# Sampling one round ahead in a windowed attention kernel: four sample buffers, eight index buffers, gathers four groups ahead

## The diff under test

Four sample buffers G replace two, eight index buffers replace four, and gathers run up to four groups ahead. VectorE makes the samples and the summed values of group w+1 in round w, behind the division of group w-2; those of group 0 are made before the first round. TensorE then sums the keys of group w at the head of round w, ahead of the product with the values, and ScalarE masks them ahead of the exponentials. The negated maximum is written by the reduction itself in place of a reduction and a multiply.

```diff
-IS = 4
+IS = 8
+GB = 4
-AHEAD = 2
+AHEAD = 4
...
-        self.G = [m.sb(f"G{i}", [P, GATHERS, CORNERS, 2 * HD]) for i in range(2)]
+        self.G = [m.sb(f"G{i}", [P, GATHERS, CORNERS, 2 * HD]) for i in range(GB)]
...
# gpsimd
-            pace.upto(n - 1)
+            pace.upto(n - 3)
...
-            pool.wait_ge(self.samples_used, n - 1)
+            if n >= GB:
+                pool.wait_ge(self.samples_used, n - GB + 1)
...
-            pace.upto(n - .5)
+            pace.upto(n - 2.5)
...
# scalar: behind the copy PT, ahead of the exponentials
+            if w < NGROUP:
+                act.wait_ge(self.ktps_ready, w + 1)
+                if w:
+                    act.wait_ge(self.dots_ready, w)
+                for h in range(HEADS):
+                    last = act.activation(self.KM[:, :, h, :], self.kt_ps.rearrange("p (w k) -> p w k", w=GP), ACT.Copy, scale=headmask[:, h:h + 1])
+                last.then_inc(self.km_ready, 1)
+                if (w + 1) % WGR == 0 and w + 1 < NGROUP:
+                    weights(w + 1)
...
# tensor: behind the transposes of E, ahead of the product with the values
+            if w < NGROUP:
+                pe.wait_ge(self.samples_used, w + 1)
+                if w:
+                    pe.wait_ge(self.km_ready, w)
+                for p in range(2):
+                    for corner in range(CORNERS):
+                        mm = pe.matmul(self.kt_ps[:, p * P:(p + 1) * P], self.M[:, corner, 0, p * 2 * HEADS:(p + 1) * 2 * HEADS, :].rearrange("p n d -> p (n d)"), ident[:, :],
+                                       start=corner == 0, stop=corner == CORNERS - 1)
+                mm.then_inc(self.ktps_ready, 1)
...
# vector
+        def samples(w):
+            k, place = w // NGR, w % NGR
+            if w % WGR == 0:
+                dve.wait_ge(self.weights_ready, w // WGR + 1)
+            dve.wait_ge(self.gathered[place], pos["gathered"] + (k + 1) * (16 * GATHERS))
+            if w:
+                dve.wait_ge(self.km_ready, w)
+                dve.wait_ge(self.kv_ready, w)
...
+        def values(w):
+            dve.wait_ge(self.samples_used, w + 1)
+            dve.tensor_tensor(M[:, 0:2, 1, :, :], M[:, 0:2, 1, :, :], M[:, 2:4, 1, :, :], ALU.add).then_inc(self.summed, 1)
+            dve.wait_ge(self.summed, w + 1)
+            if w >= VS:
+                dve.wait_ge(self.o_ready, w - VS + 1)
...
+        samples(0)
+        values(0)
...
-                dve.tensor_reduce(self.mx[:, :], S[:, :, :, :, :].rearrange("p b h a k -> p (b h a) k"), AX.X, ALU.max).then_inc(self.max_ready, 1)
-                dve.wait_ge(self.max_ready, u + 1)
-                dve.tensor_scalar(self.mx[:, :], self.mx[:, :], -1.0, None, ALU.mult).then_inc(self.s_ready, 1)
+                dve.tensor_reduce(self.mx[:, :], S[:, :, :, :, :].rearrange("p b h a k -> p (b h a) k"), AX.X, ALU.max, negate=True).then_inc(self.s_ready, 1)
...
# vector, behind the division of group v
+            pace.upto(n + .25)
+            if w + 1 < NGROUP:
+                samples(w + 1)
+                pace.upto(n + .375)
+                values(w + 1)
```

More of the change, by code:

```diff
@@ L1240, in __init__ @@
         (self.samples_used, self.summed, self.kv_ready, self.q_ready, self.qm_ready, self.ktps_ready, self.km_ready, self.dots_ready, self.dots_used,
-         self.max_ready, self.s_ready, self.e_ready, self.ptps_ready, self.pt_ready, self.o_ready, self.rec_ready, self.att_ready, self.atps_ready,
+         self.s_ready, self.e_ready, self.ptps_ready, self.pt_ready, self.o_ready, self.rec_ready, self.att_ready, self.atps_ready,
          self.at_ready, self.y_ready, self.y_used, self.x1_ready, self.wqs_ready, self.qb_summed, self.qb_ready, self.weights_ready) = (m.sem(n) for n in (
              "samples_used", "summed", "kv_ready", "q_ready", "qm_ready", "ktps_ready", "km_ready", "dots_ready", "dots_used",
-             "max_ready", "s_ready", "e_ready", "ptps_ready", "pt_ready", "o_ready", "rec_ready", "att_ready", "atps_ready",
+             "s_ready", "e_ready", "ptps_ready", "pt_ready", "o_ready", "rec_ready", "att_ready", "atps_ready",
              "at_ready", "y_ready", "y_used", "x1_ready", "wqs_ready", "qb_summed", "qb_ready", "weights_ready"))
@@ L1293, in gather @@
             entries = self.table[slot][i % HEADS].rearrange("(a n) e -> a (n e)", a=1)
-            pool.indirect_dma_start(self.G[n % 2][:, i, :, :].rearrange("p a c -> p (a c)"), None, entries,
+            pool.indirect_dma_start(self.G[n % GB][:, i, :, :].rearrange("p a c -> p (a c)"), None, entries,
                                     bass.IndirectOffsetOnAxis(ap=self.idxg[n % IS][:, i:i + 1], axis=1)).then_inc(self.gathered[n % NGR], 16)
@@ L1347, in scalar @@
                     if i and i % GP == 0:
-                        pace.upto(n + (.15, .2, .25)[i // GP - 1])
+                        pace.upto(n + (.2, .275, .35)[i // GP - 1])
                     p, h, p2 = i // (2 * HEADS), i // 2 % HEADS, i % 2
@@ L1351, in scalar @@
                 last.then_inc(self.e_ready, 1)
[L1352 to L1360, removed]
+            pace.upto(n + .45)
             if v >= 0:
@@ L1406, in tensor @@
                 mm.then_inc(self.o_ready, 1)
[L1407 to L1414, removed]
             pace.upto(n + .375)
@@ L1420, in tensor @@
                 mm.then_inc(self.atps_ready, 1)
-            pace.upto(n + .5)
             if w < NGROUP:
@@ L1449, in vector @@
         dve.tensor_scalar(self.qb[:, :], self.kt_ps[:, 0:1], c["bqs"][:, 0:1], HD ** -0.5, ALU.add, ALU.mult).then_inc(self.qb_ready, 1)
+        def samples(w):
[6 more added lines that the diff above has]
+                dve.wait_ge(self.kv_ready, w)
+            weights = self.w_ps[:, w % WGR * GATHERS * CORNERS:(w % WGR + 1) * GATHERS * CORNERS]
+            dve.tensor_tensor(M[:, :, :, :, :].rearrange("p a s n d -> p n a s d"), self.G[w % GB][:, :, :, :].rearrange("p n a (s d) -> p n a s d", s=2),
+                              weights.rearrange("p (n a s d) -> p n a s d", a=CORNERS, s=1, d=1).broadcast_to([P, GATHERS, CORNERS, 2, HD]), ALU.mult).then_inc(self.samples_used, 1)
+        def values(w):
[4 more added lines that the diff above has]
+                dve.wait_ge(self.o_ready, w - VS + 1)
+            for p2 in range(2):
+                r = slice(p2 * Q, (p2 + 1) * Q)
+                last = dve.tensor_tensor(self.vals[w % VS][r, p2, :, 0:HD], M[r, 0, 1, :, :], M[r, 1, 1, :, :], ALU.add)
+            last.then_inc(self.kv_ready, 1)
+        samples(0)
+        values(0)
         for n in range(NGROUP + 2):
```

## The program it belongs to

```python
# layer 0, per image; 4 heads of 16 channels, windows of 8 x 8 pixels
coords = base + wc * sc + off                 # sampling positions, one set per window and head
q, k, v = split(qkv(gn(x)))
k_sel = grid_sample_zeros(k, grid)            # 4 corners, each times its weight, summed
v_sel = grid_sample_zeros(v, grid)
dots = einsum('wnqd,wnkd->wnqk', q, kw) * SCALE + bias
out = einsum('wnqk,wnkd->wnqd', softmax(dots), vw)
x = x + proj(out)
# then x + conv3x3(quantize(gn(x))), x + dct_quantize(gn(x)), x + strip_layer(gn(x))
```

## Baseline

| | |
|---|---|
| median of 3 runs | 23714.31 us (23696.41 to 23762.98) |
| profiled execution | 23738.91 us, span 23736.2 us |
| PE busy | 18208.9 us (77%) |
| DVE busy | 14956.2 us (63%) |
| ACT busy | 11352.8 us (48%) |
| POOL busy | 16067.0 us (68%) |
| first and last pass begin (first write of the scaled query weights) | 493.9 us and 19888.0 us into the span |
| GpSimd idle at one change of pass, after its last gather | 13.75 us, then 23.13 us before the next gather (until at_M), which starts at 11527.33 us |
| POOL busy in 22600 to 23000 us | 0.00 us |

### Its profile

The page is one execution under the profiler, slowest core; times in us unless marked ns, Lnnn a source line. Parts: engine busy times, 40 slices in busy tenths (PEclk is TensorE's granted clock), DMA queues, the critical chain, the costliest instruction groups (busy, mean ns, idle before and its releaser), DMA issues. The chain is left out here.

```text
span 23736.2 us, 316691 instructions
## 1 busy us (share of the span) xinstructions
PE 18208.9 (77%) x109200; PEld 14920.8 (63%) x109200; DVE 14956.2 (63%) x25771; ACT 11352.8 (48%) x29174; POOL 16067.0 (68%) x16420
## 2 busy tenths in 40 slices
PE   4666567798778977788777987779777887668878
PEld 2455446677566765676656775667656766557756
DVE  6655567655775567755776557765677555565563
ACT  1345545544455544554445444555445544544442
POOL 1777777776777667777677776777677767777700
PEclk7777778899888988899888998889888998879999
DMA  8246354866648764686647676486655865435767
GB/s 217 73 119 186 111 144 118 226 196 200 157 128 245 210 173 129 177 237 199 178 127 211 210 209 155 127 228 208 187 135 150 249 197 156 122 106 170 210 187 229
DMA packets 3006534, 4150.76 MB, mean 175 GB/s; under 512 B 553328, under 2 KB 2516848, under 8 KB 2869744
## 3 DMA queue, kind: packets, MB, share of 16 engines
q1 hardware_dynamic: 2472624, 3053.45, 44.8%
q0 software_dynamic: 524288, 1074.79, 16.1%
q10 hardware_dynamic: 8000, 2.06, 0.1%
HBM read 2707.29 MB, written 1421.34 MB: 174 GB/s over the span
## 5 line engine op out<-in xcount | busy, mean ns | idle before, releaser
L1294 POOL DMA_INDIRECT at_G<-table,at_idxg x16384 | 15968.5, 975 | 6318.5 <-issue 4854.2
L1350 ACT ACTIVATE at_E<-at_S,at_mx 128x64 f32<-128x64 f32 x16384 | 4055.3, 334 | 1258.0 <-DVE at_mx L1465 1228.7
L1412 PE MATMUL kc_attention<-kc_ident,at_M 128*128 128x128 f32 x16384 | 2923.4, 352 | 1844.4 <-DVE at_M L1473 1842.7
L1412 PEld LDWEIGHTS kc_attention<-kc_ident,at_M 128*128 128x128 f32 x16384 | 2735.4, 260 | 2035.1 <-DVE at_M L1473 1920.3
L1500 DVE SCALAR_TENSOR_TENSOR at_x<-kc_attention,kc_pb,at_x 128x256 f32<-128x256 f32 x1024 | 495.5, 484 | 5280.5 <-PE kc_attention L1435 5061.7
L1404 PE MATMUL kc_attention<-at_vals,at_PT 128*128 128x68 f32 x16384 | 2321.0, 301 | 848.0 <-DVE at_S L1457 471.9
L1356 ACT ACTIVATE at_KM<-kc_attention,kc_headmask 128x256 f32<-128x256 f32 x4096 | 1600.0, 473 | 2782.6 <-PE kc_attention L1412 2781.6
L1473 DVE TENSOR_TENSOR at_M<-at_G,kc_attention 128x2048 f32<-128x2048 f32 x1024 | 2335.7, 2281 | 920.4 <-DMA at_G<-table,at_idxg 848.0
L1404 PEld LDWEIGHTS kc_attention<-at_vals,at_PT 128*128 128x128 f32 x16384 | 2231.4, 217 | 1034.2 <-ACT at_PT L1340 530.8
L1427 PE MATMUL kc_attention<-at_KM,at_Qm 128*128 128x256 f32 x8192 | 2306.8, 432 | 326.3 <-ACT at_KM L1356 324.2
L1322 ACT ACTIVATE at_Qm<-kc_attention,at_qb 64x256 f32<-64x256 f32 x2048 | 957.9, 468 | 2945.7 <-PE kc_attention L1377 2927.2
(11 more groups left out here) (239 smaller groups left out, 27919.4 us busy)
## 6 DMA issues: line engine op xcount, KB each, us to landing
table<-tb_T SPq DMA_DIRECT2D x1984, 256.0 KB, 5.5
pl_mt<-pool_matrices SPq DMA_DIRECT2D x512, 596.0 KB
at_G<-table,at_idxg POOLq DMA_INDIRECT x16384
cv_xr<-x_padded SPq DMA_DIRECT2D x256, 640.0 KB
st_x<-in_x SPq DMA_DIRECT2D x256, 512.0 KB, 9.8
tb_x<-in_x SPq DMA_DIRECT2D x256, 512.0 KB, 6.9
at_x<-in_x SPq DMA_DIRECT2D x256, 512.0 KB
x_padded<-at_x SPq DMA_DIRECT2D x256, 512.0 KB
```

The lines of the kernel that those rows point to most:

```text
L1294: pool.indirect_dma_start(self.G[n % 2][:, i, :, :].rearrange("p a c -> p (a c)"), None, entries, bass.IndirectOffsetOnAxis(ap=self.idxg[n ...
L1350: last = act.activation(self.E[:, p, h, p2, :], self.S[:, p, h, p2, :], ACT.Exp, bias=self.mx[:, i:i + 1])
L1412: mm = pe.matmul(self.kt_ps[:, p * P:(p + 1) * P], self.M[:, corner, 0, p * 2 * HEADS:(p + 1) * 2 * HEADS, :].rearrange("p n d -> p (n d)" ...
```

## Expected

GpSimd was taken to bound most of a pass, its gathers needing 20.8 ms. About 650 of its 1464 us of waits for at_M and indices would go: 23714 - 650 = 23064, predicted as 23070 us, range 22800 to 23420.

## On the chip

The edit saved 2.3% of the run time.

The changed kernel takes 23191.79 us (median of 4 runs, 23148.5 to 23241.0) against 23738.65 us for the kernel before on the same chip (4 runs): a ratio of 0.9767 with a 95% interval of 0.9737 to 0.9797, so 547 us faster. The forecast was 23070 us, with a range of 22800 to 23420.

The account below looks back on a forecast made before the run.

Parts of the forecast that it names:

- Step 1: GpSimd's gathers: 1.27 us each with issue, 20.3 us a group, 20.8 ms in all, left as they are.
- Step 2: Attention round: at_M (2.3 us) and gather waits (848 us in all) leave the dots-to-dots way; round falls 2 to 4 us.
- Step 3: Sample buffers between GpSimd and VectorE: four also smooth uneven rounds; no separate size given.
- Step 4: TensorE, busy 192 of 200 us around 10600: its own bound for a few hundred us of each pass.
- Step 5: GpSimd's waits for indices: eight index buffers should end most of the 314 us.
- Step 6: Change of pass: GpSimd idles about 37 us, mostly until the first samples; 8 of these, some 300 us, stay.
- The way to slower: VectorE stops for gathers before at_x, key sums precede values product: 0.3 us a round, about 24020 us; slower 0.07.

## Looking back

### Why the prediction was right, and where it missed

**The outcome and its cause.** The change made the kernel 547 us faster (23738.65 to 23191.79 us, ratio 0.9767), inside the range and 122 us above the 23070 us forecast. The main cause: the attention's round, which was as long as GpSimd's issue of sixteen gathers (20.4 us a group), became some 2 us shorter than it in the first 80 of 128 rounds, and the lead of four groups then carried GpSimd through the last 48, where TensorE makes the rounds longer. GpSimd's waits for VectorE's samples fell from 1149.9 us to 316.4 us, and some 200 us of what is left are the first wait of each pass, which the kernel before has too (188 us). With half of the gathers left out, the first 80 rounds took 20.8 us each in the old order and 18.5 us in the new one, the last 48 took 21.9 and 21.6 us. Neither half of the change does it alone: with the buffers and the lead alone the kernel took 23603.66 us, with the order alone 23493.66 us, and a pass fell by 20.6, 33.4 and, with both, 81.0 us.

**Step 1, GpSimd's gathers are the floor.** Right. 20.8 ms was forecast to stay; after the change they take 15949.2 + 4963.8 = 20913 us, and between the two changes of pass looked at GpSimd waits 13.8 us in all, where it waited 130.5 us.

**Step 2, the round falls by 2 to 4 us because the samples leave its chain.** Right in size for the first 80 rounds (2.3 us with half the gathers left out of both kernels), 0.3 us for the last 48. The reason given was incomplete. Samples one round ahead, with key sums and masks left in their old places, made the kernel slower than before: 24016.69 us, ratio 1.0109 (1.0081 to 1.0137). VectorE may fill M, the one buffer of weighted samples, whose weights share a bank with the key sums, only once the masks of the group before are made, and those then stood behind 3.9 us of exponentials. The moves that the prediction passed over, or counted as a risk, carry the gain: with the masks alone put back it was 23526.7 us, and putting the sums back as well cost a further 490 us.

A term that the prediction did not name is in the 2.3 us too. The key sums, which stood behind a wait for samples of 1842.7 us in all, now stand behind transposes with 22.2 us of idle time, and a matmul of theirs takes 307 ns in place of 352, 0.54 us less a round. At a granted clock of 1.00 (2.4 GHz) they take 278 and 276 ns, at 0.50 (1.2 GHz) 430 and 421, and about a fifth of them ran at the lower level in the changed kernel, where nearly half had. TensorE's pause did not go away but moved ahead of the transposes (1602.5 us for at_x, VectorE's last addition of the round, 10.9 us before). No run tells how much of the 2.3 us is this clock and how much the shorter chain.

**Step 3, four buffers smooth uneven rounds.** Right, but only on top of the new order. In the old one each round is as long as GpSimd's, so four buffers fill: 2.6 to 2.8 groups are gathered when the long rounds begin and 3.9 some 11 to 15 rounds later, and the waits of rounds 80 to 127 fell only from 74.3 to 66.3 us. In the new order 1.1 to 1.3 groups are gathered at round 80, the four buffers are not full before round 109, and four in place of two took these waits from 62.9 to 13.8 us.

**Step 4, TensorE keeps a few hundred us of each pass for itself.** Half right. It is the bound there: it is busy 940 of 1017 us from round 80 on in the changed kernel, and the rounds take 21.6 us even with half the gathers gone. But a round longer than GpSimd's costs nothing while GpSimd may run ahead. By an estimate from these figures, 48 rounds at some 1.2 us over 20.4 us are 58 us, and the room from 1.2 to four groups is 57 us; as the rounds are uneven, 13.8 us of waits remain there.

**Step 5, eight index buffers end most of the 314 us of waiting for indices.** Wrong. Those 314 us are one wait: GpSimd's first gather of the program waits for the setup to finish, 314.45 us before and 316.02 us after. A sum over 16384 instructions with one releaser should be split into its count and longest wait before it is called recoverable.

**Step 6, a change of pass costs GpSimd 37 us, eight times over.** There are seven changes. After the first, they took 37 to 42 us in the kernel before and 52 to 60 us after the change: 26.9 to 30.1 us until at_mv, GpSimd's last instruction of a pass, and 23.9 to 30.2 us until the first samples. What grew is the wait for at_mv, and it grew by the order of work, not by the lead: it is 26.9 to 29.8 us with the order alone and 13.7 to 14.0 us with the buffers and the lead alone, against 13.8 to 15.4 us in the kernel before. By the program's order the reason is that GpSimd's last gathers need the pass's last samples, which are now made one round earlier, while the pass ends no earlier behind them. The eight waits for at_mv rose from 144.7 to 291.2 us, 90 us of it at the seven changes and 56 us at the end of the last pass, where no gather is left to make.

**The sum.** 650 us were forecast as recovered out of 1464, which wrongly included the 314. Of the true 1150 us of GpSimd's waits for samples (at_M) 833 went; 147 came back as waits for at_mv and 110 as longer issue (4854.2 to 4963.8 us), and the gathers themselves took 19 us less. In the profiled spans eight passes gave 641 us, close to the forecast. The setup took 43.9 us more, as four groups instead of two are gathered ahead of the first pass with nothing beside them (the first pass began at 536.1 us with the buffers and the lead alone, at 494.5 us with the order alone), and the last image's layers took 100 us more, by TensorE's clock and not by the change (below). Two errors of opposite sign, waits counted that could not fall and a TensorE bound that four buffers hid, brought the number near, which is in part luck.

**The way to slower** (VectorE stopping for the next gathers ahead of at_x, each round 0.3 us longer, about 24020 us) did not happen in the changed kernel. VectorE does wait for gathers longer (1120 us, 848 before), but where it does, GpSimd is the bound anyway. The kernel with only the samples moved came out at 24017 us by another route, the wait for the masks; that it met the forecast's 24020 us is chance.

### What to carry to other kernels

When two loops of nearly equal length meet, find out first how long each would be alone: leaving out half the work of the one showed the other's round (20.8 and 18.5 us against 20.4 us) far better than busy shares did. A deeper lead pays only where short rounds first make room for it and long rounds then use it up, so shorten the round and deepen the lead together. Before an instruction is moved one round ahead, follow what frees its output: here a single buffer and a shared PSUM bank made the early samples a loss of 1.1% until the sums and masks that free them were moved too.

### What the runs showed that was not expected

**A short operation behind gathers stops VectorE without costing time.** In the changed kernel VectorE stands for 29.6 us at round 56 of a pass, as the power of the DCT's statistics sits in GpSimd's program behind gathers that are issued up to four groups ahead:

```profile
9736.31 10.59 POOL L796 TENSOR_TENSOR kc_dc_tmp<-kc_dc_tmp,kc_minus_half 128x64 f32<-128x64 f32 x1
...
9746.94 0.20 DVE L780 COPY kc_aff<-kc_dc_tmp 128x64 f32<-128x64 f32 x1 [29.63 <-POOL kc_dc_tmp L796]
```

The round takes 48 us, yet GpSimd, the bound, waits for nothing around it, and VectorE catches up on the gathers that have landed meanwhile: counted at the start of a group's samples, with that group in the count, 1.1 groups are gathered for group 56 and 2.3 for group 68, and rounds 72 to 79, short in the kernel before too (19.9 us in such a pass), take 17.9 us on average. Over the eight passes VectorE waits 223.4 us for this power, against 10.7 us in the kernel before, 25.8 us with the buffers alone and 87.7 us with the order alone. The Trainium skill, "PSUM — Partial Sum Buffer", section "Engine vs sequencer instructions", calls the queues of ScalarE, VectorE and GpSimd strict FIFO; the trace agrees, with these 29.6 us.

**TensorE's clock in the last image's filter.** Both kernels run the same instructions there, behind a stretch in which TensorE is busy 35 of 100 us. Of the kernel before (windows of 100 us; busy us of PE, PEld, DVE, ACT and POOL, then the granted clock, the DMA share and GB/s), and then of the changed kernel:

```profile
23456.00:23556.00 100.00, 35.65 (x98) 18.99 (x97) 33.80 (x52) 13.84 (x21) 0.00 (x0) 0.67 0.57 176
23556.00:23656.00 100.00, 100.00 (x824) 100.00 (x824) 47.96 (x68) 20.30 (x34) 0.00 (x0) 0.92 0.83 262
```

```profile
22859.00:22959.00 100.00, 34.97 (x98) 19.07 (x96) 33.81 (x52) 13.84 (x21) 0.00 (x0) 0.65 0.56 173
22959.00:23059.00 100.00, 100.00 (x465) 100.00 (x463) 27.03 (x39) 11.34 (x19) 0.00 (x0) 0.50 0.48 150
23059.00:23159.00 100.00, 100.00 (x465) 100.00 (x464) 28.01 (x40) 11.34 (x19) 0.00 (x0) 0.50 0.48 150
```

The granted clock rose to its upper level (2.4 GHz) soon in the one and stayed at 0.50, its lower level (1.2 GHz), for about 200 us in the other, with TensorE busy all the time: 465 matmuls in 100 us in place of 824, and 100 us more until the end. It is not the change that does this: the changed kernel with half its gathers left out took 1075.8 us for these last layers, with two buffers and a lead of two 1075.7 us. The kernel with only the samples moved took 1159.4 us there, with 100 us at a clock of 0.51 and TensorE busy all the time. The four times of the changed kernel form two pairs, near 23150 and near 23237 us; that the same stretch parts them fits, as do the mean granted clocks of the four executions (0.871 in the short pair, 0.868 and 0.869 in the long one), but only the profiled one, 23241.0 us, was seen, and what decides between the two courses stays open.
